# The last eight output tiles: six are built twice on PE, ACT scales four, POOL adds the shift ahead

## What was changed

Six of the eight tiles (positions 0 to 5) go through PE a second time: once the first identity matmul has read acc, POOL adds the shift to acc, and when the first DVE or ACT pass has read the bank, PE rebuilds the bank from the shifted acc and the same three products. The final DVE pass adds the gain product to that bank, and its result is stored at once. ACT scales the tiles at positions 0, 2, 6 and 7 instead of 2 and 5, and no longer copies the bank; POOL multiplies them by the gain, and adds the shift for 6 and 7. The last head's reciprocals and products are issued half by half.

```diff
--- before.py
+++ after.py
@@ -187,7 +187,7 @@
         fin_t = v_parts[:].rearrange("p a h d -> p (a h d)")
         fin_high, fin_low = (hT_s[:, e].rearrange("p c n -> p (c n)") for e in range(2))
         fin_rcp = p32[:, 1, 0:QW]
-        fin_copy = [p32[:, 0, 0:512], p32[:, 0, 512:1024]]
+        fin_z = [p32[:, 3 + n // 2, n % 2 * 512:n % 2 * 512 + 512] for n in range(6)]
         fin_bn = p32[:, 2, 0:48].rearrange("p (t c) -> p t c", c=6)
         fin_mv = p32[:, 2, 64:80].rearrange("p (c t) -> p t c", c=2)
         fin_std = p32[:, 2, 128:144].rearrange("p (c t) -> p t c", c=2)
@@ -269,10 +269,13 @@
         fin_stat = sem("fin_stat")
         fin_pow = sem("fin_pow")
         fin_scaled = sem("fin_scaled")
+        fin_gained = sem("fin_gained")
+        fin_begun = sem("fin_begun")
+        fin_shifted = sem("fin_shifted")
+        fin_again_done = sem("fin_again_done")
         fin_y = sem("fin_y")
         fin_act = sem("fin_act")
         fin_pool = sem("fin_pool")
-        fin_ready = sem("fin_ready")
         fin_out = sem("fin_out")
 
         LAST = ITERS - 1
@@ -291,9 +294,9 @@
         LATE_HIGH_STEP = {5: 0, 6: 1}
         ATT_LAST = 128 * ((NV - 4) // 2) + 64
         FIN_ORDER = [0, 2, 4, 6, 1, 3, 5, 7]
-        ACT_TILES = (2, 5)
-        FIN_LAST = [((ACT_TILES.index(n) + 1 if n in ACT_TILES else n + 1 - sum(m < n for m in ACT_TILES)),
-                     2 * sum(m < n for m in ACT_TILES)) for n in range(8)]
+        ACT_TILES = (0, 2, 6, 7)
+        GAINED = (1, 3, 4, 5)
+        FIN_POOL = {0: 1, 2: 2, 6: 4, 7: 6}
 
         ONE = 1
         start_at_one = [*qk_out, *v_out, rcp_out, out_summed, out_pool]
@@ -723,7 +726,7 @@
                                  o_stage[HD * e:HD * e + HD, 1, half * 128:half * 128 + 128]).then_inc(fin_in[half], 16)
             for n, t in enumerate(FIN_ORDER):
 
-                sp.wait_ge(fin_ready, n + 1)
+                sp.wait_ge(fin_y, n + 1)
                 T = 2 * END + t
                 sp.dma_start(out_rows[T * 128:(T + 1) * 128, :], acc[t]).then_inc(fin_out, 16)
 
@@ -911,6 +914,20 @@
                 for m, (left, rp) in enumerate(((fin_high, 0), (fin_high, 1), (fin_low, 0))):
                     mm = pe.matmul(FIN_BANK[n], left[:, rows], wp_s[:, rp, DC - 1, :], start=False, stop=(m == 2))
                 mm.then_inc(fin_projected, 1)
+
+            def fin_again(n):
+
+                t = FIN_ORDER[n]
+                if n in ACT_TILES:
+                    pe.wait_ge(fin_act, ACT_TILES.index(n) + 1)
+                else:
+                    pe.wait_ge(fin_gained, GAINED.index(n) + 1)
+                pe.wait_ge(fin_shifted, n + 1)
+                rows = slice(t * 128, (t + 1) * 128)
+                pe.matmul(FIN_BANK[n], f_ident, acc[t], start=True, stop=False)
+                for m, (left, rp) in enumerate(((fin_high, 0), (fin_high, 1), (fin_low, 0))):
+                    mm = pe.matmul(FIN_BANK[n], left[:, rows], wp_s[:, rp, DC - 1, :], start=False, stop=(m == 2))
+                mm.then_inc(fin_again_done, 1)
 
             def pre_part(t):
 
@@ -1072,9 +1089,11 @@
                     pe.wait_ge(fin_normed, 2)
                     for m in range(2):
                         fin_part(m)
-                pe.matmul(FIN_BANK[n], f_ident, acc[t], start=True, stop=False)
+                pe.matmul(FIN_BANK[n], f_ident, acc[t], start=True, stop=False).then_inc(fin_begun, 1)
             for m in range(2, 8):
                 fin_part(m)
+            for n in range(6):
+                fin_again(n)
 
 
         @block.scalar
@@ -1231,12 +1250,11 @@
                 act.wait_ge(fin_in[half], 64)
                 parts = [rows.rearrange("p (e h n) -> p e h n", h=2, n=128)[:, :, half] for rows in (fin_high, fin_t)]
                 nc.scalar.activation(parts[0], parts[1], ACT.Copy).then_inc(fin_hi, 1)
-            for n, t in enumerate(FIN_ORDER):
-                if n in ACT_TILES:
-
-                    act.wait_ge(fin_scaled, ACT_TILES.index(n) + 1)
-                    nc.scalar.activation(acc[t], FIN_BANK[n], ACT.Identity, scale=fin_std[:, n, 1:2], bias=fin_nb[:, n:n + 1])
-                    nc.scalar.activation(fin_copy[ACT_TILES.index(n)], FIN_BANK[n], ACT.Copy).then_inc(fin_act, 1)
+            for m, n in enumerate(ACT_TILES):
+                act.wait_ge(fin_scaled, m + 1)
+                dst = fin_z[n] if n < 6 else acc[FIN_ORDER[n]]
+                nc.scalar.activation(dst, FIN_BANK[n], ACT.Identity, scale=fin_std[:, n, 1:2], bias=fin_nb[:, n:n + 1]
+                                     ).then_inc(fin_act, 1)
 
 
         @block.vector
@@ -1366,8 +1384,6 @@
                 for half in range(2):
                     cols = slice(half * 128, half * 128 + 128)
                     V.reciprocal(fin_rcp[:, cols], ps_s[:, cols]).then_inc(fin_chain, 1)
-                for half in range(2):
-                    cols = slice(half * 128, half * 128 + 128)
                     dve.wait_ge(fin_chain, 4 + half)
                     V.tensor_tensor(o_stage[:, 1, cols], ps_o[:, cols], fin_rcp[:, cols], ALU.mult).then_inc(fin_normed, 1)
                 for half in range(2):
@@ -1386,17 +1402,25 @@
 
             def fin_rows(n):
 
-                t = FIN_ORDER[n]
                 dve.wait_ge(fin_pow, n // 2 + 1)
                 if n in ACT_TILES:
                     V.tensor_tensor(fin_nb[:, n:n + 1], fin_std[:, n, 0:1], fin_std[:, n, 1:2], ALU.mult).then_inc(fin_scaled, 1)
                     return
-                V.scalar_tensor_tensor(out=acc[t], in0=FIN_BANK[n], scalar=fin_std[:, n, 0:1], in1=gq_s[:, 0, :],
-                                       op0=ALU.add, op1=ALU.mult).then_inc(fin_chain, 1)
-                done = 6 + n - sum(m < n for m in ACT_TILES)
-                dve.wait_ge(fin_chain, done)
-                V.scalar_tensor_tensor(out=acc[t], in0=acc[t], scalar=fin_std[:, n, 1:2], in1=FIN_BANK[n],
-                                       op0=ALU.mult, op1=ALU.add).then_inc(fin_y, 1)
+                V.scalar_tensor_tensor(out=fin_z[n], in0=FIN_BANK[n], scalar=fin_std[:, n, 0:1], in1=gq_s[:, 0, :],
+                                       op0=ALU.add, op1=ALU.mult).then_inc(fin_gained, 1)
+
+            def fin_final(n):
+
+                t = FIN_ORDER[n]
+                if n < 6:
+                    dve.wait_ge(fin_again_done, n + 1)
+                if n in ACT_TILES:
+                    dve.wait_ge(fin_pool, FIN_POOL[n])
+                    V.tensor_tensor(acc[t], FIN_BANK[n], fin_z[n] if n < 6 else acc[t], ALU.add).then_inc(fin_y, 1)
+                else:
+                    dve.wait_ge(fin_gained, GAINED.index(n) + 1)
+                    V.scalar_tensor_tensor(out=acc[t], in0=fin_z[n], scalar=fin_std[:, n, 1:2], in1=FIN_BANK[n],
+                                           op0=ALU.mult, op1=ALU.add).then_inc(fin_y, 1)
 
             def ring_item(s, item, m, bank):
 
@@ -1516,11 +1540,18 @@
             last_norm()
             for n in range(8):
                 fin_stats(n)
-                if n % 2 and n > 1:
+                if n in (3, 5, 7):
                     fin_rows(n - 3)
                     fin_rows(n - 2)
+                if n == 5:
+                    for m in (0, 1):
+                        fin_final(m)
+            for n in (2, 3):
+                fin_final(n)
             for n in (6, 7):
                 fin_rows(n)
+            for n in range(4, 8):
+                fin_final(n)
 
 
         @block.gpsimd
@@ -1666,18 +1697,20 @@
                 pool.drain()
                 G.tensor_tensor(fin_std[:, both, 1], fin_std[:, both, 1], minus_half[:], ALU.pow).then_inc(fin_pow, 1)
 
-            def fin_last(n, taken, count):
-
+            def fin_shift(n):
+
+                pool.wait_ge(fin_begun, n + 1)
                 t = FIN_ORDER[n]
-                if n in ACT_TILES:
-                    pool.wait_ge(fin_act, taken)
-                    G.tensor_tensor(acc[t], acc[t], gq_s[:, 0, :], ALU.mult).then_inc(fin_pool, 1)
-                    pool.wait_ge(fin_pool, count + 1)
-                    G.tensor_tensor(acc[t], acc[t], fin_copy[ACT_TILES.index(n)], ALU.add).then_inc(fin_pool, 1)
-                    pool.wait_ge(fin_pool, count + 2)
-                else:
-                    pool.wait_ge(fin_y, taken)
-                G.tensor_tensor(acc[t], acc[t], gq_s[:, 1, :], ALU.add).then_inc(fin_ready, 1)
+                G.tensor_tensor(acc[t], acc[t], gq_s[:, 1, :], ALU.add).then_inc(fin_shifted, 1)
+
+            def fin_gain(n):
+
+                pool.wait_ge(fin_act, ACT_TILES.index(n) + 1)
+                rows = fin_z[n] if n < 6 else acc[FIN_ORDER[n]]
+                G.tensor_tensor(rows, rows, gq_s[:, 0, :], ALU.mult).then_inc(fin_pool, 1)
+                if n >= 6:
+                    pool.wait_ge(fin_pool, FIN_POOL[n] - 1)
+                    G.tensor_tensor(rows, rows, gq_s[:, 1, :], ALU.add).then_inc(fin_pool, 1)
 
             def pair_add(g, s, j, near=False):
 
```

(9 more changed lines are left out.)

## The program it belongs to

```python
def _sln(h, w, ln_g, ln_b, Wg, bg, Wb, bb):
    mu = jnp.mean(h, axis=-1, keepdims=True)
    var = jnp.mean((h - mu) ** 2, axis=-1, keepdims=True)
    ln = (h - mu) / jnp.sqrt(var + EPS) * ln_g + ln_b
    gamma = (w @ Wg.T + bg)[:, None, :]
    beta = (w @ Wb.T + bb)[:, None, :]
    return gamma * ln + beta

B, N, D = hidden.shape                      # 4, 1024, 512; 16 heads of 32
h = _sln(hidden, w, ln_g, ln_b, Wg, bg, Wb, bb)
qkv = (h @ Wqkv.T + bqkv).reshape(B, N, num_heads, hd, 3)
...
att = jax.nn.softmax(energy, axis=-1) / D ** 0.5
out = jnp.einsum('bhqk,bhkd->bhqd', att, v)
out = jnp.moveaxis(out, 1, 2).reshape(B, N, D)
out = out @ Wp.T + bp
h1 = out + hidden
h2 = _sln(h1, w, ln_g, ln_b, Wg, bg, Wb, bb)
return h2 + h1
```

## Where the time went without the edit

| | before |
|---|---|
| median of 3 executions | 1368.04 us (1365.77 to 1773.35) |
| profiled execution, own time | 1368.86 us |
| its span in the profile | 1367.0 us |
| mean granted TensorE clock | 0.982 |
| PE busy | 1296.2 us (95%) |
| DVE busy | 1054.9 us (77%) |
| POOL busy | 1030.2 us (75%) |
| ACT busy | 701.5 us (51%) |

### One profiled run, no edit

One profiled execution on the slowest core, in us unless ns is written; L12 is line 12 of the kernel. 1 busy time (PEld: TensorE's weight loads), 2 busy tenths in 40 slices (PEclk: granted clock), 3 DMA queues, 4 the chain that ended last, 5 costly groups with the idle time before them and its releaser, 6 DMA issues.

```text
span 1367.0 us, 33449 instructions
## 1 busy us (share of the span) xinstructions
PE 1296.2 (95%) x10244; PEld 907.2 (66%) x10244; DVE 1054.9 (77%) x1754; ACT 701.5 (51%) x1374; POOL 1030.2 (75%) x641
## 2 busy tenths in 40 slices
PE   7898999999999999999999999999999999999993
PEld 4787776767676767677676767767655565655662
DVE  5334788888888888888787978888887989887635
ACT  4221355556565555555555555555555656555441
POOL 1554286777777699999999999998875757676945
PEclk9899899999999999999999999999999999999997
DMA  7467544444343554545543554535463434253321
GB/s 249 139 203 203 139 119 110 123 100 129 77 131 79 165 131 143 152 116 146 136 129 106 158 151 135 136 96 153 121 164 99 124 89 122 80 140 93 77 69 65
DMA packets 218183, 174.17 MB, mean 127 GB/s; under 512 B 105429, under 2 KB 186453, under 8 KB 218105
## 3 DMA queue, kind: packets, MB, share of 16 engines
q1 hardware_dynamic: 215032, 171.16, 45.8%
q10 hardware_dynamic: 3072, 2.04, 0.5%
HBM read 113.29 MB, written 58.51 MB: 126 GB/s over the span
## 4 chain that ended last, share of the span: by engine, by line
PE 55%; issue 15%; POOL 13%; DVE 8%; DMA 3%; POOLq 2%; ACT 2%; SPq 1%; DVEq 1%; ACTq 0%
PE ps_o L869 12%; PE ps_st L852 10%; POOL p L1693 8%; PE ps_a L838 8%; PE ps_w L743 7%; PE ps_w L801 5%; PE ps_s L889 4%; DVE half_max L1404 4%; PE ps_st L838 2%; PE ps_st L801 2%; DVE p L1331 1%; POOL h_tile L1559 1%; POOLq L1549 1%; PE ps_w L924 1%; DMA x_tile<-in_x 1%
## 5 line engine op out<-in xcount | busy, mean ns | idle before, releaser
L1165 ACT ACTIVATE p<-ps_st 128x512 f32<-128x512 f32 x864 | 485.9, 599 | 419.4 <-PE ps_st L852 391.5
L1693 POOL TENSOR_TENSOR p<-p 128x1024 f32<-128x1024 f32 x192 | 499.8, 2603 | 152.4 <-PE ps_o L869 143.9
L1404 DVE TENSOR_REDUCE half_max<-ps_a 128x1 f32<-128x512 f32 x729 | 483.2, 684 | 121.3 <-PE ps_a L838 117.3
L852 PE MATMUL ps_st<-q_stack,k_stack 98*128 98x512 f32 x1024 | 415.8, 408 | 6.8 <-ACT p L1165 1.7
L838 PE MATMUL ps_a<-k_stack,q_stack 96*128 96x512 f32 x729 | 306.8, 423 | 10.2 <-DVE half_max L1404 8.1
L852 PEld LDWEIGHTS ps_st<-q_stack,k_stack 98*128 98x128 f32 x1024 | 194.5, 190 | 72.0 <-ACT p L1165 41.1
L869 PE MATMUL ps_o<-p,v_head 128*32 128x256 f32 x3456 | 207.7, 380 | 0.0
L838 PEld LDWEIGHTS ps_a<-k_stack,q_stack 96*128 96x128 f32 x729 | 137.8, 190 | 85.5 <-issue 39.8
L1404 DVE TENSOR_REDUCE half_max<-ps_st 128x1 f32<-128x512 f32 x231 | 158.0, 684 | 25.0 <-PE ps_st L838 24.6
L801 PEld LDWEIGHTS ps_w<-hT_s,wqkv_s 128*128 128x128 f32 x1056 | 157.7, 190 | 20.4
L801 PE MATMUL ps_w<-hT_s,wqkv_s 128*128 128x256 f32 x1056 | 161.9, 281 | 0.0
(11 more groups left out here) (197 smaller groups left out, 1448.7 us busy)
## 6 DMA issues: line engine op xcount, KB each, us to landing
qk_scratch<-qkT_s SPq DMA_DIRECT2D x108, 256.0 KB, 2.4
q_stack<-qk_scratch SPq DMA_DIRECT2D x192, 128.0 KB, 2.6
k_stack<-qk_scratch SPq DMA_DIRECT2D x192, 128.0 KB, 2.9
x_tile<-in_x SPq DMA_DIRECT2D x34, 256.0 KB, 4.6
gq_s<-gain_bias_scratch SPq DMA_DIRECT2D x16, 512.0 KB, 4.3
v_scratch<-v_parts SPq DMA_DIRECT2D x32, 256.0 KB, 4.6
v_head<-v_scratch SPq DMA_DIRECT2D x64, 128.0 KB, 2.3
res_t<-in_x SPq DMA_DIRECT2D x24, 256.0 KB, 3.5
```

The costliest lines, as they stand in the source:

```text
L852: pe.matmul(ps_st[:, (ST_BANK_WIDE if wide else ST_BANK)[2 * k + e], :], k_stack[0:98, s, k * 128:(k + 1) * 128], q_stack[0:98, s, e * 512 ...
L1165: nc.scalar.activation(p_of(step // 8, tiles)[:, k, e * 512:(e + 1) * 512], ps_st[:, (ST_BANK_WIDE if tiles else ST_BANK)[2 * k + e], :], ...
L1404: V.tensor_reduce(half_max[:, s % 2, item:item + 1], A_BANK[bank], AX.X, ALU.max).then_inc(a_used, 1)
L1693: G.tensor_tensor(p[:, 4 * h + 3, :], p[:, 4 * h + 2 - j % 2, :], p[:, 4 * h + 3, :], ALU.add).then_inc(pair_added, 1)
```

## On the chip

The kernel needs nearly the same time, 0.24% less.

The changed kernel takes 1363.32 us (median; 1361.31 to 1365.52), the kernel before 1366.82 us over the same rounds; the ratio is 0.9976 with a 95% interval of 0.9969 to 0.9984. One of the thirteen executions of the kernel before took 1773.35 us and is left out of the ratio, whose fast runs alone give a saving of 3.3 us. The medians differ by 3.5 us, a quarter of one per cent, but clear of the noise. The profiled executions have spans of 1361.5 and 1367.0 us.

What follows compares the result with a forecast made beforehand. Waits through DVE, ACT, then nearly gapless POOL until 1364.5 us bound the end. Last store issued about 1361.1, plus 2.5 us, gives 1363.6, saving 3.4 us including the halves' 0.8; predicted 1364.6 us, range 1361.5 to 1368.0.

Steps and rivals of the forecast that it cites:

- The end is POOL's list: Last 35 us: POOL almost without a gap until 1364.5 us; shortened, four POOL ops end at 1360.3, last store issued about 1361.1.
- Reciprocal and product by halves: Last head: half 0 copied out about 0.88 us earlier, ACT's copies start earlier by that much; estimate 0.8 us saved.
- The six adds move to where POOL stands idle: Six POOL shifts move ahead, from releases at about 1333 us to near 1341, just as the first power is due.
- PE's rebuilds: 9.4 us, at full clock: Six rebuilds on PE, each 0.86 us identity and about 0.7 us products, from about 1345.5 to near 1355 us.
- The way to a slower kernel that was named: Clock falls between PE's rebuilds; they cost 3 us each, end near 1364, kernel about 1370 us; no separate chance given.
- DVE's passes, laid out at 0.75 us each: DVE at the kernel's end: final pass of 0.75 us after POOL's ops at 1360.3, last store issued at about 1361.1.

## Afterwards

### Why the prediction came out right, and where its terms were wrong

The main cause: POOL's six adds of the shift (the last term of six of the last eight output tiles) moved off the end of its list into a time in which it was idle. The end is measured from the first reciprocal of the last head to the end of the program. It took 34.58 us before the change and 31.72 us after it. With the rest of the change kept and those six adds put back at the end of POOL's list, it took 34.09 us, and the median was 1367.49 us against 1367.35 us of the kernel before, timed beside it.

The forecast was 1364.6 us, a saving of 3.4 us; measured are 3.5 us by the medians (interval 2.2 to 4.2 us, from the ratio's bounds and 1366.82 us) and 2.86 us by the two traces of the end. Point by point:

- *The end is POOL's list; shortened, it ends when ACT's pass on position 6 (the seventh of the eight tiles) and four POOL operations have ended.* Right. ACT's pass was laid out 22.0 us behind the first reciprocal (1354.4 - 1332.42) and began after 22.46 us; the last final pass was to end after 28.7 us and ended after 29.2.
- *Reciprocal and product by halves save 0.8 us.* Mis-sized alone, and wrong together with the rest. In the kernel before, this part by itself shortened the end by 0.57 us. One reciprocal alone takes 0.96 us where the two took 1.77 together, so DVE's first multiplication by a reciprocal began 0.99 us behind the first reciprocal instead of 1.69, which is 0.70 us earlier and not 0.88; ACT's first copy began 0.64 us earlier. In the changed kernel it is worth nothing: with the halves undone the end took 31.72 us, the same as with them.
- *The six adds move to where POOL stands idle; the sum has no term for what they cost there.* This is the step that failed. POOL was idle there, but DVE was not: its two subtractions (both inputs in SBUF) ran beside POOL's adds and took 1.69 and 1.77 us instead of 0.69, and POOL's adds 1.74 and 1.71 us instead of 1.26. PE's first product of the projection's last quarter, which waits for the first subtraction, came 6.64 us behind the first reciprocal, where 5.65 us were to be had. With a pause in POOL's list until the subtractions were done, the same work took 0.69 and 1.27 us and the end 30.84 us: the collision costs 0.88 us by these two traces, while the medians, 1363.32 us without and 1363.38 us with the pause, don't resolve it. It also swallows the halves, for a subtraction that is ready 0.6 us earlier still ends 0.55 us behind POOL's running add. With the pause, the halves were worth 0.64 us again.
- *PE's rebuilds: 9.4 us, at full clock.* Nearly right: 9.8 us, granted clock 1.00 and then 0.95. They began 14.1 us behind the first reciprocal where 13.1 were laid out. Leaving them out shortened the end by 1.18 us; 0.86 us of this is DVE's wait for the second rebuild. The way to a slower kernel that was named, a clock that falls between rebuilds to 0.50, did not happen; PE was busy for 4.93 of the 5 us up to 1352 us.
- *Why the sum held although a term failed.* The first product came 1.16 us later than laid out (6.64 against 5.48 us, which is the 6.28 us of before less 0.8), but the way from there to ACT's pass on position 6 took 15.8 us (1336.42 to 1352.24) where the prediction has 16.5. So only 0.5 us of the delay reached the end. In part DVE's passes, laid out at 0.75 us each, follow one another more closely: the final passes of positions 2 and 3 start 0.60 us apart (1350.80 and 1351.40). The rest of the 0.7 us is not traced to single passes. That 3.4 us and the 3.5 us of the medians agree so well is partly luck; the trace of the end says 2.86 us.

The Trainium skill, "SBUF — State Buffer", section "SBUF: two separate sides", says that VectorE and GpSimd share one pair of SBUF ports as an exclusive lock, taken for a whole instruction, also by a VectorE operation with two SBUF inputs against a GpSimd operation that reads SBUF. The traces agree: the subtraction that began at 1334.59 us ended 0.55 us after POOL's add had (1336.28 and 1335.73 us), and the reciprocal and the products of the same stretch, which read one tensor from PSUM, kept their 0.95 and 0.29 us beside the adds, as they had with POOL idle.

### What to carry to other kernels

Work that is taken off the end of one engine's list is worth what the next limit leaves of it: six adds of 1.26 us, 7.6 us of POOL, gave 2.4 us here and 3.25 us with the pause (34.09 less 30.84), since POOL then waits for ACT. When the work is put into an idle time of its engine, look at what the other engines do there: GpSimd's adds beside VectorE's SBUF-to-SBUF operations cost the chain 0.9 us and hid a second gain of 0.6 us, which is part of the 0.9. A wait that keeps them apart gets it back, as the traces of the end show. For a change at one end of a long program, measure from a mark in the trace that stands just ahead of it: in eight executions the first weight load of one score matmul came anywhere between 147.9 and 153.3 us, a spread of 5.4 us, more than the change brings.

### What the runs showed of the hardware

The traces of the collision between DVE's subtractions and POOL's adds look like an alternation and not like a sharing in proportion. The first subtraction waits for the add that is running, then the next add waits for the subtraction. In the changed kernel the subtractions take 1.69 and 1.77 us where they need 0.69, the adds 1.74 and 1.71 where they need 1.26, so POOL loses 0.5 us per turn and DVE 1.0. With both reciprocals ahead of both products again, the first subtraction was ready 0.62 us later and took 0.62 us less, 1.08 us.

A small operation is held up as well. In the kernel before, DVE's product of two single columns takes 0.13 us with POOL idle and 0.87 us beside POOL's adds, and it ends with the first of them (1354.54 and 1354.5 us):

```profile
1349.06 0.13 DVE L1392 TENSOR_TENSOR p<-p 128x1 f32<-128x1 f32 x1
...
1353.25 2.49 POOL L1680 TENSOR_TENSOR qkT_s<-qkT_s,gq_s 128x512 f32<-128x512 f32 x2
1353.67 0.87 DVE L1392 TENSOR_TENSOR p<-p 128x1 f32<-128x1 f32 x1
```

The granted clock followed what PE did: from 1347 to 1352 us it was 1.00 (2.4 GHz) with PE rebuilding, where the same window of the kernel before, with PE idle, has 0.93 on average, and the next one 0.50 (1.2 GHz).
